# Recommendation kernel: the top MLP in one piece behind the last layer 2, with two quarters of its first layer ahead of it

**Trace summary.** The page is one execution under the profiler, slowest core; times in us unless marked ns, Lnnn a source line. Parts: engine busy times, 40 slices in busy tenths (PEclk is TensorE's granted clock), DMA queues, the critical chain, the costliest instruction groups (busy, mean ns, idle before and its releaser), DMA issues.

```text
span 628.8 us, 7699 instructions
## 1 busy us (share of the span) xinstructions
PE 594.3 (95%) x2034; PEld 381.9 (61%) x2034; DVE 570.1 (91%) x542; ACT 341.6 (54%) x401; POOL 494.0 (79%) x310
## 2 busy tenths in 40 slices
PE   0469999999999999999999999999999999999997
PEld 0136575756667575757666575757666675757654
DVE  3189999999999999999999999999999999999641
ACT  2244565638375565637375566637374656647431
POOL 5637898989888898989898898989898898839160
PEclk9989999999999999999999999999999999999999
DMA  7584765535365646536364656546254656540000
GB/s 236 157 264 133 255 189 194 175 114 182 103 216 149 217 158 209 166 123 193 105 208 127 207 167 208 166 159 201 77 180 137 213 162 209 165 175 26 1 0 0
DMA packets 77865, 99.41 MB, mean 158 GB/s; under 512 B 28816, under 2 KB 32178, under 8 KB 77724
## 3 DMA queue, kind: packets, MB, share of 16 engines
q1 hardware_dynamic: 69724, 92.96, 45.4%
q10 hardware_dynamic: 3008, 5.03, 2.5%
q0 software_dynamic: 5120, 1.29, 1.8%
HBM read 97.96 MB, written 5.47 MB: 164 GB/s over the span
## 4 chain that ended last, share of the span: by engine, by line
PE 93%; DMA 3%; POOL 1%; issue 1%; ACT 0%; ACTq 0%; DVE 0%; SPq 0%; POOLq 0%; DVEq 0%
PE acc L798 89%; DMA x_tiles<-x_scratch 1%; DMA gathered_x<-table_dram,rows 1%; DMA x_scratch<-gathered_x 1%; PE acc L819 1%; PE h L819 1%; POOL gathered_x L444 0%; DVE z L518 0%; POOL z_lo L453 0%; DMA x_scratch<-x_scratch 0%; ACTq L746 0%; PE acc L827 0%; PE h L870 0%; PE h L813 0%; PE acc L813 0%
## 5 line engine op out<-in xcount | busy, mean ns | idle before, releaser
L453 POOL TENSOR_TENSOR z_lo<-z,z_hi 128x1024 fp32r<-128x1024 f32 x144 | 341.3, 2398 | 66.5 <-ACT z_hi L636 64.4
L518 DVE TENSOR_TENSOR z<-x_tiles,h 128x1024 f32<-128x1024 f32 (+2 forms) x288 | 325.5, 1185 | 31.7 <-DMA x_tiles<-x_scratch 14.3
L798 PE MATMUL acc<-z,w_raw 128*128 128x512 f32 (+1 forms) x544 | 243.4, 595 | 1.0 <-DVE z L518 1.0
L636 ACT ACTIVATE z_hi<-z 128x1024 fp32r<-128x1024 f32 x144 | 152.5, 1060 | 142.5 <-DVE z L518 133.6
L798 PE MATMUL acc<-z_hi,w_lo 128*128 128x512 f32 x480 | 209.5, 436 | 4.6 <-POOL z_lo L453 4.6
L444 POOL DMA_INDIRECT gathered_x<-table_dram,rows x160 | 151.9, 949 | 49.7 <-issue 48.4
L798 PE MATMUL acc<-z_lo,w_hi 128*128 128x512 f32 x480 | 190.2, 396 | 0.0
L798 PE MATMUL acc<-z_hi,w_hi 128*128 128x512 f32 x448 | 177.4, 396 | 0.0
L798 PEld LDWEIGHTS acc<-z,w_raw 128*128 128x128 f32 (+1 forms) x544 | 103.5, 191 | 114.7 <-issue 103.0
L518 DVE TENSOR_TENSOR z_psum<-x_tiles,h 128x1024 f32<-128x1024 f32 x96 | 117.4, 1223 | 0.5
L528 DVE TENSOR_TENSOR z_lo<-z_psum,z_hi 128x1024 fp32r<-128x1024 f32 x96 | 115.2, 1219 | 0.8 <-ACT z_hi L636 0.8
(11 more groups left out here) (60 smaller groups left out, 74.9 us busy)
## 6 DMA issues: line engine op xcount, KB each, us to landing
x_tiles<-x_scratch SPq DMA_DIRECT2D x80, 512.0 KB, 5.3
x_tiles<-x_scratch SPq DMA_DIRECT2D x32, 1024.0 KB, 5.3
x_tiles<-x_scratch SPq DMA_DIRECT2D x16, 256.0 KB, 7.0
x_tiles<-x_scratch SPq DMA_DIRECT2D x32, 128.0 KB, 6.2
x_same_in<-x_scratch SPq DMA_DIRECT2D x47, 78.0 KB
x_scratch<-x_scratch SPq DMA_DIRECT2D x15, 234.0 KB
gathered_x<-table_dram,rows POOLq DMA_INDIRECT x160, 2.4
x_tiles<-w_split_dram ACTq DMA_DIRECT2D x1, 1152.0 KB, 5.7
```

The lines of the kernel that those rows point to most:

```text
L453: nc.gpsimd.tensor_tensor(z_lo[0:k, q, 0:n, :], z[0:k, s, 0:n, :], z_hi[0:k, q, 0:n, :].bitcast(F32), ALU.subtract)\
L518: nc.vector.tensor_tensor(to, in0, h.unsqueeze(1).broadcast_to([k, n, COLS]), ALU.mult).then_inc(z_ready, 1)
L636: nc.scalar.activation(z_hi[0:k, q, 0:n, :], of, ACT.Copy)\
L798: final = nc.tensor.matmul(acc[:, :], w, of, start=(first and t == j and u == 0), stop=(last and t == j + n - 1 and u == len(parts) - 1))
```

**Timings so far.**

| what | value |
|---|---|
| median of 3 runs | 628.49 us (628.39 to 628.88) |
| profiled execution | 630.62 us, its span 628.8 us, mean granted TensorE clock 0.995 |
| TensorE (PE) | 594.3 us busy, 95% of the span, 2034 matmuls |
| VectorE (DVE) | 570.1 us, 91% |
| GpSimd (POOL) | 494.0 us, 79% |
| ScalarE (ACT) | 341.6 us, 54% |
| the chain that ended last | 93% PE, 89% of the span in the matmuls of the three layers (L798) |
| GpSimd's `z_lo` of one group (L453) | 2398 ns, 144 of them |
| VectorE's product of one group (L518) | 1185 ns, 288 of them |
| ScalarE's `z_hi` of one group (L636) | 1060 ns |
| ScalarE's ReLU of the tower, 128x480 (L691) | 0.66 us |

**Computes.**

```python
def cin(x, W0, W1, W2, b0, b1, b2):           # x: (512, 39, 16)
    h, outs = x, []
    for i, S in enumerate([128, 128, 128]):
        Wr = Ws[i].reshape(39, h.shape[1], S)
        out = relu(einsum('bfd,bgd,fgs->bsd', x, h, Wr) + bs[i][None, :, None])
        if i != 2:
            h, direct = out[:, :64], out[:, 64:]
        else:
            direct = out
        outs.append(direct)
    return sum(concatenate(outs, axis=1), axis=-1)   # (512, 256)

e = stack([tbl_f[ids[:, f]] for f in range(39)], axis=1)
h = concatenate([cin(e, ...), dense_ctx], axis=1)    # (512, 272)
h = maximum(h @ W_top1 + b_top1, 0)                  # (512, 512)
h = maximum(h @ W_top2 + b_top2, 0)                  # (512, 256)
y = h @ W_top3                                       # (512, 1)
```

**Modification.** The first part of the tower is no longer computed before layer 2. In front of layer 2 stand only two of the four 128-wide quarters of the tower's first layer, for 480 samples. Behind layer 2 come the last 32 samples of those two quarters, the other two quarters for all 512, the whole second layer for all 512, and the third layer in two halves of 256 samples. The last 32 samples have no layout of their own any more; one transfer writes the output. Two small loads and a memset that only that layout needed are gone.

```diff
-TOP_LOADS = 7
+TOP_LOADS = 5
...
-TOWER_PARTS = [(0, BATCH - ROWS), (BATCH - ROWS, BATCH)]
+TOWER_EARLY, TOWER_LAST = slice(0, BATCH - ROWS), slice(BATCH - ROWS, BATCH)
+TOWER_ALL = slice(0, BATCH)
+TOP_EARLY = 2
...
+        y_acc = [bank[0:1, 0:BATCH // 2] for bank in (accs[0], h1)]
+        top1_acc = [accs[0], h1, z_psum[:, 0, :], z_psum[:, 1, :]]
+        top2_acc = [z_psum[:, 2, :], z_psum[:, 3, :]]
...
         @block.sync
-            sp.wait_ge(y_ready, 1)
-            sp.dma_start(out[0:b0, :].rearrange("b a -> a b"), y_sb[:, 0:b0]).then_inc(out_written, 16)
             sp.wait_ge(y_ready, 2)
-            sp.dma_start(out[b0:b1, :], y_last[:, :]).then_inc(out_written, 16)
-            sp.wait_ge(out_written, 32)
+            sp.dma_start(out.rearrange("b a -> a b"), y_sb[:, :]).then_inc(out_written, 16)
+            sp.wait_ge(out_written, 16)
...
         @block.vector
-            dve.wait_ge(y_acc_ready, 1)
-            nc.vector.tensor_copy(y_sb[:, :], y_acc).then_inc(y_ready, 1)
-            dve.wait_ge(top_loaded, 16 * TOP_LOADS)
-            dve.wait_ge(y_acc_ready, 2)
-            nc.vector.scalar_tensor_tensor(weighted, last_acc, 0.0, wt3_all[:, :], ALU.max, ALU.mult,
-                                           accum_out=y_last[:, :]).then_inc(y_ready, 1)
+            for half in range(2):
+                at = slice(half * BATCH // 2, (half + 1) * BATCH // 2)
+                dve.wait_ge(y_acc_ready, half + 1)
+                nc.vector.tensor_copy(y_sb[:, at], y_acc[half]).then_inc(y_ready, 1)
...
         @block.scalar
+            def top1_relus():
                 for m in range(4):
+                    act.wait_ge(top1_acc_ready, m + 1)
+                    nc.scalar.activation(top1[:, m, :], top1_acc[m][:, :], ACT.Relu, bias=bt1_sb[:, m:m + 1])\
+                        .then_inc(top1_ready, 1)
+
+            def top2_relus():
+                act.wait_ge(top2_acc_ready, 1)
+                nc.scalar.activation(top2[:, 0, :], top2_acc[0], ACT.Relu, bias=bt2_sb[:, 0:1]).then_inc(top2_ready, 1)
+                act.wait_ge(top2_acc_ready, 2)
+                for half in range(2):
+                    at = slice(half * BATCH // 2, (half + 1) * BATCH // 2)
+                    nc.scalar.activation(top2[:, 1, at], top2_acc[1][:, at], ACT.Relu, bias=bt2_sb[:, 1:2])\
+                        .then_inc(top2_ready, 1)
...
                         finish1(c, run)
-                        if run == FINAL:
-                            act.wait_ge(top_loaded, 16 * TOP_LOADS)
-                            top1_relus(0)
...
             finish2(Chunk(CHUNKS - 1), FINAL)
-            top2_relu(1)
-            top1_relus(1)
+            act.wait_ge(top_loaded, 16 * TOP_LOADS)
+            top1_relus()
+            top2_relus()
...
         @block.tensor
+            def tower_early():
                 pe.wait_ge(top_loaded, 16 * TOP_LOADS)
                 pe.wait_ge(pooled01_ready, CHUNKS - 1)
                 pe.wait_ge(pooled2_ready, CHUNKS - 1)
 
                 pe.wait_ge(z_ready, made(CHUNKS - 1, END1, FINAL))
+                for m in range(TOP_EARLY):
+                    top1_begin(m, TOWER_EARLY)
+                    top1_end(m, TOWER_EARLY)
+
+            def tower():
+
+                pe.wait_ge(pooled01_ready, CHUNKS)
                 for m in range(4):
+                    top1_begin(m, TOWER_LAST if m < TOP_EARLY else TOWER_ALL)
                 pe.wait_ge(pooled2_ready, CHUNKS + 1)
                 for m in range(4):
+                    top1_end(m, TOWER_LAST if m < TOP_EARLY else TOWER_ALL).then_inc(top1_acc_ready, 1)
+                for m in range(2):
+                    for t in range(4):
+                        pe.wait_ge(top1_ready, t + 1)
+                        last = nc.tensor.matmul(top2_acc[m], wt2_sb[:, t, 128 * m:128 * (m + 1)], top1[:, t, :],
+                                                start=(t == 0), stop=(t == 3))
+                    last.then_inc(top2_acc_ready, 1)
+                for m in range(2):
+                    for half in range(2):
+                        at = slice(half * BATCH // 2, (half + 1) * BATCH // 2)
+                        pe.wait_ge(top2_ready, 1 + m * (half + 1))
+                        last = nc.tensor.matmul(y_acc[half], wt3_sb[:, m:m + 1], top2[:, m, at],
+                                                start=(m == 0), stop=(m == 1))
+                        if m == 1:
+                            last.then_inc(y_acc_ready, 1)
...
                     if run == FINAL and g == END0 + 1:
-                        tower_part0()
-                    if run == FINAL and g == len(GROUPS) - 1:
-                        begin_part1()
+                        tower_early()
...
             iteration(Chunk(CHUNKS - 1), FINAL)
-            end_part1()
+            tower()
```

More of the change, by code:

```diff
@@ L177 @@
 AFTER_POOL01 = END0 + 8
-AFTER_TOP2 = END0 + 6
 assert AFTER_POOL01 > END0
@@ L182, with build @@
 assert not of_mode("V", GROUPS0) and len({Z_SLOT[g] for g in LAYER0}) == N0
-def build(nc, table, ids, bases, dense, w0, w0_mirror, w1, w2, w_split, b0, b1, b2, wt1, bt1, wt2, bt2, bt2_row, wt3, wt3_row, out):
+def build(nc, table, ids, bases, dense, w0, w0_mirror, w1, w2, w_split, b0, b1, b2, wt1, bt1, wt2, bt2, wt3, out):
     ctx = ExitStack()
@@ L240, in build @@
         wt3_sb = sb("wt3_sb", [128, 2])
-        wt3_all = sb("wt3_all", [ROWS, 256])
-        bt2_sb_row = sb("bt2_sb_row", [1, 256])
-        ones = sb("ones", [1, ROWS])
         bt1_sb = sb("bt1_sb", [128, 4])
@@ L248, in build @@
         top2 = x_tiles[:, 4:6, :]
-        weighted = x_tiles[0:ROWS, 6, 0:256]
         y_sb = sb("y_sb", [1, BATCH])
-        y_last = sb("y_last", [ROWS, 1])
         accs = [ps("acc0"), ps("acc1")]
@@ L286, in build @@
         dense_ready = sem("dense_ready")
-        ones_ready = sem("ones_ready")
         w0_summed = sem("w0_summed")
@@ L424, in _ @@
             iteration(Chunk(CHUNKS - 2), False)
-            b0, b1 = TOWER_PARTS[1]
-            sp.wait_ge(y_ready, 1)
-            sp.dma_start(out[0:b0, :].rearrange("b a -> a b"), y_sb[:, 0:b0]).then_inc(out_written, 16)
             sp.wait_ge(y_ready, 2)
-            sp.dma_start(out[b0:b1, :], y_last[:, :]).then_inc(out_written, 16)
-            sp.wait_ge(out_written, 32)
+            sp.dma_start(out.rearrange("b a -> a b"), y_sb[:, :]).then_inc(out_written, 16)
+            sp.wait_ge(out_written, 16)
         @block.gpsimd
@@ L592, in _ @@
             nc.vector.memset(wt1_raw, 0.0).then_inc(dense_cleared, 1)
-            nc.vector.memset(ones[:, :], 1.0).then_inc(ones_ready, 1)
             dve.wait_ge(mirror_loaded, 48)
@@ L679, in finish2 @@
                     .then_inc(direct2_ready, 1)
-            def top1_relus(part):
-                b0, b1 = TOWER_PARTS[part]
+            def top1_relus():
                 for m in range(4):
[L684 to L692, removed]
+                    act.wait_ge(top1_acc_ready, m + 1)
[9 more added lines that the diff above has]
+                        .then_inc(top2_ready, 1)
             def iteration(c, run=None, first=False):
@@ L698, in iteration @@
                     high(c.n, g, run)
-                    if run == FINAL and g == AFTER_TOP2:
-                        top2_relu(0)
                     if g == AFTER2 and not first:
@@ L763, in _ @@
             act.dma_start(bt2_sb[:, :], bt2).then_inc(top_loaded, 16)
-            act.dma_start(wt3_all[:, :], wt3_row.broadcast_to([ROWS, 256])).then_inc(top_loaded, 16)
-            act.dma_start(bt2_sb_row[:, :], bt2_row).then_inc(top_loaded, 16)
             with act.Fori(1, CHUNKS - 1, 2) as i:
@@ L801, in group, with top1_begin, top1_end @@
                 final.then_inc(z_used, 1)
-            def top1_begin(part, m):
-                b0, b1 = TOWER_PARTS[part]
+            def top1_begin(m, samples):
                 at = slice(128 * m, 128 * (m + 1))
[L807 to L832, removed]
+                nc.tensor.matmul(top1_acc[m][:, samples], wt1_sb[:, 0, at], pooled01[:, samples], start=True, stop=False)
+                nc.tensor.matmul(top1_acc[m][:, samples], wt1_parts[:, at], dense_parts[:, samples],
+                                 start=False, stop=False)
+            def top1_end(m, samples):
+                return nc.tensor.matmul(top1_acc[m][:, samples], wt1_sb[:, 1, 128 * m:128 * (m + 1)],
+                                        pooled2[:, samples], start=False, stop=True)
+            def tower_early():
                 pe.wait_ge(top_loaded, 16 * TOP_LOADS)
@@ L837, in tower_part0 @@
                 pe.wait_ge(z_ready, made(CHUNKS - 1, END1, FINAL))
-                for m in range(4):
[L839 to L862, removed]
+                for m in range(TOP_EARLY):
[3 more added lines that the diff above has]
+                pe.wait_ge(pooled01_ready, CHUNKS)
+                for m in range(4):
+                    top1_begin(m, TOWER_LAST if m < TOP_EARLY else TOWER_ALL)
```

(1 more changed line is left out.)

**After the run.** The edit saved 0.80% of the run time.

The changed kernel takes 624.37 us (median of 5 runs, 623.16 to 625.21), the kernel before beside it 628.88 us (628.39 to 630.21). The two medians differ by 4.5 us. The ratio over all runs is 0.9920, with a 95% interval of 0.9900 to 0.9939, which is 5.0 us (3.8 to 6.3): more than the 2.7 us that were forecast. The profiled execution has a span of 622.6 us, where that of before had 628.8 us.

What follows compares the result with a forecast made beforehand. TensorE sets the last chunk's end today; after the change the feed tightens, with split groups hanging on GpSimd. Layer 2 ends 11.1 us earlier, 8.4 us come back behind it: -2.7 us, so 625.8 us, range 624.6 to 627.3.

Steps and rivals of the forecast that it cites:

- the 2.7 us that were forecast: Whole kernel: 11.1 us gained up to layer 2's end, 8.4 us back behind it, net -2.7 us, so 625.8 us.
- what sets the end of layer 2: Last chunk: TensorE starts at 592.1, needs 15.2 us, waits about 1 us for products; layer 2 ends near 608.4, 11.1 us gained.
- GpSimd's low part of the first split group: Start of layer 2: first split product at about 594.6, its low part at 598.1, GpSimd taking 2.4 us each.
- The strongest other outcome: Layer 2: GpSimd's low parts, delayed by VectorE and chained waits, cost 4 us more: 629.8 us; held unlikely, no own chance.
- the tail: Behind layer 2: matmuls with ReLUs beneath, half ReLUs, third layer and copy take 14.3 us against 5.9; 8.4 us come back.
- the output transfer: Kernel's end, behind VectorE's last instruction: the output store was taken as equal before and after, so no term in the sum.

**Why the kernel became faster, and why the forecast was too small.**

**The main cause.** The kernel before did the first layer of the tower and most of its second, for 480 samples, on TensorE between layer 1 and layer 2 of the last chunk, while VectorE stood 7.4 us for want of a free buffer. With most of it gone from there, layer 2 ends 20.06 us behind layer 1 and not 31.00 us: 10.94 us gained. The work done behind layer 2 in its place lengthens the stretch from layer 2 to the end of VectorE's last instruction from 5.87 us to 14.15 us: 8.28 us given back. The store of the output then ends 1.8 us sooner behind that instruction (1.64 us in place of 3.43 us). Sum: -10.94 + 8.28 - 1.79 = -4.45 us. The measured gain (4.5 us between the medians; 5.0 us by the ratio, 3.8 to 6.3) agrees with it.

**Why more was gained in front than given back behind.** TensorE's tower got shorter in all. Layer 2 takes it 13.86 + 1.36 = 15.2 us in either kernel. Before, 21.1 us of the 36.3 us from the end of layer 1 to TensorE's last matmul (624.84) were not layer 2. After, 18.1 us of the 33.35 us (to 620.10) are not layer 2: 1.2 us of waits for the feed and 17.0 us of tower. The difference of 3.0 us is best explained by the last 32 samples, which had matmuls of their own before (chain of the kernel before, start, duration, what):

```profile
616.35 0.14 PE z_psum L808 x2
...
617.60 0.55 PE h L857 x2
618.14 1.36 PE acc L798 x5
...
621.20 1.01 PE z_psum L813 x8
...
623.10 1.74 PE h L870 x8
```

Beginning them takes 618.14 - 616.35 = 1.79 us, finishing their first layer 1.01 us and their second 1.74 us: 4.5 us for 32 of 512 samples. A part of that comes back after the change, as more or wider matmuls and longer waits. In one piece the second layer for all 512 is 6.87 us, where it was 3.49 + 2.42 + 0.81 = 6.7 us for 480. This split of the gain is read from the two chains; no run took it alone.

**Right: what sets the end of layer 2.** The forecast took the two quarters in front of layer 2 for 3.7 us of TensorE, then the feed by VectorE and GpSimd as the limit, with about 1 us of waits, and gave 11.1 us gained. It was 10.94 us, with 1.2 us of waits. It had GpSimd's low part of the first split group ready 9.6 us behind the end of layer 1 (598.1 against 588.50); it came after 9.68 us. The strongest other outcome that it named, GpSimd's low parts held up by VectorE working beside it, did not come: three of them took 7.08 us in a row, 2.36 us each, where 2.4 us were assumed. With the two quarters also moved behind layer 2 the end of layer 2 stayed (20.05 us behind layer 1), and the whole tail grew by 2.8 us: a direct test that TensorE has room in front of layer 2 and none behind. That this part came within 0.2 us is not luck: its terms came out right one by one.

**Right: the tail.** The forecast added up the matmuls behind layer 2 with the tower's ReLUs hidden under them, and gave 14.3 us against 5.9 us. It was 14.15 us.

**Wrong: the output transfer, taken as equal.** The forecast put the change of the last store at nothing and gave no reason. This is the step that failed, and it was most of the miss: 1.8 us on a forecast of 2.7. The kernel before ended on a store of 32 numbers from 32 partitions, 3.4 us from its issue to the end of the span; the changed one ends on a row of 512 numbers from one partition, 1.6 us. With only the form of that last store changed (its last 32 outputs are then not the computed ones), the kernel before became 1.6 us faster (ratio 0.9974, 0.9958 to 0.9990), and its trace shows 1.5 us in place of 3.4. With the last 32 outputs again taken from 32 partitions the changed kernel showed 3.4 us, and with the same 32 as a second row 1.5 us. The forecast with this term is 625.8 - 1.8 = 624.0 us, beside the measured 624.37. The term could have been sized as an open one: the trace of before has 3.4 us behind the last issue and no row of the other form at an end, so the range should have reached down by a good part of it.

**A fixed cost of transfers.** The Trainium skill, "DMA: Bandwidth & Descriptors", section "Anatomy of one DMA — SWDGE (gpsimd) path", gives GpSimd's transfers a fixed cost of about 2.0 us that scales with nothing, most of it the wait until the last byte is confirmed. That section is about transfers that GpSimd issues, and these two stores are issued by SyncE, so it doesn't decide the case. Carried over to them it would have made the two forms equal, and the traces disagree with that: 1.5 us and 3.4 us for the same 128 bytes. They agree that the time goes into the end of the transfer: with 32 partitions all 48 packets had started by 626.39, and the last confirmation came at 628.40.

**No part of the result: the earlier layers.** In the profiled executions layer 1 of the last chunk ended at 588.50 before and 586.75 after. But the kernel before with only its last store changed had 586.81, and the changed kernel with only its store changed 588.70, each with the code of its own parent up to there. The spread between executions is larger than the 1.75 us: it is 2.5 us from end to end over eight traces, so only stretches counted from the end of layer 1 can be compared to a tenth of a microsecond. A small effect of the change ahead of that point is not ruled out.

**What stays open.** Why 32 numbers from 32 partitions cost 1.9 us more. From 16 partitions of two numbers it was 1.7 us from issue to end, and from 4 partitions of eight 1.6 us. So it is neither the spread over partitions as such nor a price for each piece in step with their number. The traces place it: with 32 partitions ten of the sixteen confirmations come together, 626.57 to 626.69, as all sixteen do with 16 partitions, and the other six follow up to 628.40 in steps of 0.4 us. What holds these up, the 4-byte size or the count above 16, was not tried.

**What to carry to other kernels.**

Work that one engine does ahead of a stage is free only as far as that engine would wait for the stage's feed anyway. Find the moment at which the first fed group can start, and put in front just what fits (here 3.7 us). Count the rest once, where it stands: here moving most of the tower gave 10.9 us in front and took 8.3 us behind. Look also at what a small batch kept apart costs: here 4.5 us for 32 of 512 samples.

Count a kernel's last transfer as a term of its own. When a change alters its form, its time from issue to the end of the span need not be the old one; here it was 3.4 us for a column over 32 partitions and 1.5 to 1.6 us for a row.

**What the runs showed of the hardware that was not expected.**

The last store's time from issue to the end of the span depends on how its 128 bytes lie: 1.5 us from one partition, 1.6 us from 4, 1.7 us from 16, and 3.4 us from 32 partitions with one number each (4 and 16 partitions in one trace each). A row of all 512 numbers took 1.6 us. The extra time is in the confirmations: with 32 partitions six of sixteen (seven in the changed kernel) came one after another in steps of 0.4 us, the last 1.7 us behind the first ten; with 16 partitions all sixteen came within 0.16 us. The packets of SyncE's queue, first with two rows, then with 16 partitions, then with 32 (queue, packets, MB, share):

```profile
q1 hardware_dynamic: 69678, 92.96, 46.3%
```

```profile
q1 hardware_dynamic: 69708, 92.96, 45.6%
```

```profile
q1 hardware_dynamic: 69724, 92.96, 46.1%
```

From a row to 16 partitions 30 packets are added and 0.2 us; from 16 to 32 partitions 16 more, and 1.7 us. The Trainium skill, "DMA: Bandwidth & Descriptors", section "Why a DMA increments its semaphore by 16 and not by 1", says that a transfer is split over the largest number of engines, 16 at most, that divides the slowest dimension of both its sides, and that the last descriptor of each engine is the one that raises the semaphore. By it both the 16 and the 32 partitions go over 16 engines, with one piece for each or two. The traces agree: both show 16 updates of the semaphore, and with one packet for each piece and one for each engine's update that makes 32 and 48 packets, which is what they record. The row shows one update and 2 packets, and the queue's totals differ from it by 30 and 46. Whether two pieces on one engine are what delays the updates, no run here shows.
